# Slots without tokens at the head of a layer, and four buffers for the weighted rows of slots

## The diff under test

Slots that no token uses get the first numbers of a layer. The number `unused` is the slots of the layer less those filled; each expert's first slot is moved up by it, and the tables of order and codes are made from `slot number - unused`. The weighted rows go to four buffers `ys`: the two `yb`, and tiles 5 and 6 of `xacc`, which hold the residual until the layer's last store of a tile (`acc_out`). The copy of slot s then waits for the scatter of slot s - 4. Loops of ScalarE are unrolled so that each buffer is known when the program is made.

```diff
+YB = 4
...
+        ys = [yb[0][:, :], yb[1][:, :], xacc[:, 5, :], xacc[:, 6, :]]
...
                 nc.gpsimd.indirect_dma_start(acc_d[l][:, :], bass.IndirectOffsetOnAxis(ap=slot_i[:, s:s + 1], axis=0),
-                                             yb[s % 2][:, :], None, compute_op=ALU.add).then_inc(y_out, 16)
+                                             ys[s % YB], None, compute_op=ALU.add).then_inc(y_out, 16)
...
-            def copy_y(l, s, par, first=False):
+            def copy_y(l, s, at, first=False):
                 act.wait_ge(unit_done, U[l] + 2 * NT + s + 1)
                 if first:
-                    act.wait_ge(base_out[par], 16 * (NT // 2) * (l + 1))
+                    if at < 2:
+                        act.wait_ge(base_out[at], 16 * (NT // 2) * (l + 1))
+                    else:
+                        act.wait_ge(acc_out, 16 * NT * (l + 1))
                     act.wait_ge(slots_known, l + 1)
                 else:
-                    act.wait_ge(y_out, 16 * l * SLOTS[0] + 16 * (s - 1))
-                nc.scalar.activation(yb[par][:, :], Y[:, :], ACT.Copy, scale=slot_w[:, ds(s, 1)]).then_inc(y_copied, 1)
+                    act.wait_ge(y_out, s * 16 + 16 * (l * SLOTS[0] - YB + 1))
+                nc.scalar.activation(ys[at], Y[:, :], ACT.Copy, scale=slot_w[:, ds(s, 1)]).then_inc(y_copied, 1)
...
+                at = tabf[:, DOWNCODE, 0:NS]
+                link(nc.vector.tensor_scalar(unused[:, :], ends[:, E - 1:E], -1.0, float(NS), ALU.mult, ALU.add))
+                link(nc.vector.tensor_scalar(at, iota_s[:, 0:NS], unused[:, :], None, ALU.subtract))
+                link(nc.vector.tensor_tensor(rs, each_e(at, NS), over(ends, NS), ALU.is_gt))
...
-                link(nc.vector.tensor_scalar(rB[:, 0:NS], iota_s[:, 0:NS], ends[:, E - 1:E], None, ALU.is_le))
+                link(nc.vector.tensor_scalar(rB[:, 0:NS], at, 0.0, None, ALU.is_gt))
...
                 link(nc.vector.tensor_tensor(ntiles[:, 0:E], ends[:, 0:E], ntiles[:, 0:E], ALU.subtract))
+                link(nc.vector.tensor_scalar(ntiles[:, 0:E], ntiles[:, 0:E], unused[:, :], None, ALU.add))
```

More of the change, by code:

```diff
@@ L137, in in_slot @@
             return flat_ratio[:, K * NT * P:K * NT * (P + 2 * n)].rearrange("p (k a s) -> p k a s", k=K * NT, a=2)
+        unused = sb("unused", [P, 1])
         slot_w = sb("slot_w", [P, SM])
@@ L645, in _, with slot @@
                 u0 = U[l] + 2 * NT
-                def slot(s, par, silu_of=True, x_of=True, first=False):
+                def slot(s, k, silu_of=True, x_of=True, first=False):
+                    par = k % 2
                     here = changed(s)
@@ L658, in slot @@
                         silu(s + (u0 + 2), par)
-                    copy_y(l, s, par, first)
+                    copy_y(l, s, k % YB, first)
                 def slot_of(s, first=False):
-                    slot(s, s % 2, s + 2 < NS, s + 3 < NS, first)
+                    slot(s, s, s + 2 < NS, s + 3 < NS, first)
                 for s in range(2):
@@ L673, in _ @@
                 if l == 0:
-                    with act.Fori(0, SLOT_ROUNDS) as i:
+                    for s in range(2, 2 + 8):
+                        slot_of(s, first=s < YB)
+                        if s % 4 == 2:
+                            exps(NW // 2 + 1 + s // 4, (s // 4 + 1) % 2)
+                    with act.Fori(1, SLOT_ROUNDS) as i:
                         for k in range(8):
-                            slot(i * 8 + (2 + k), k % 2)
+                            slot(i * 8 + (2 + k), 2 + k)
                             if k % 4 == 0:
@@ L684, in _ @@
                 else:
[L685 to L689, removed]
+                    for s in range(2, 2 + YB):
+                        slot_of(s, first=s < YB)
+                    rounds = (NS - 5) // YB
+                    with act.Fori(1, rounds) as i:
+                        for k in range(YB):
+                            slot(i * YB + (2 + k), 2 + k)
+                    for s in range(2 + YB * rounds, NS):
                         slot_of(s)
@@ L873, in place_tables @@
                 over = lambda a, n: a[:, 0:E].rearrange("p (a e) -> p a e", a=1).to_broadcast([P, n, E])
-                by_slot = lambda n: iota_s[:, 0:n].rearrange("p (s a) -> p s a", a=1).to_broadcast([P, n, E])
+                each_e = lambda a, n: a[:, 0:n].rearrange("p (s a) -> p s a", a=1).to_broadcast([P, n, E])
                 counts, ntiles, ends, filled = cnt
@@ L892, in place_tables @@
                 ro = rD[:, 0:NO * E].rearrange("p (s e) -> p s e", s=NO)
-                link(nc.vector.tensor_tensor(ro, by_slot(NO), over(filled, NO), ALU.is_gt))
+                link(nc.vector.tensor_tensor(ro, each_e(iota_s, NO), over(filled, NO), ALU.is_gt))
                 link(nc.vector.tensor_reduce(rB[:, 0:NO], ro, AX.X, ALU.add))
@@ L897, in place_tables @@
                 rs = rD[:, 0:NS * E].rearrange("p (s e) -> p s e", s=NS)
-                link(nc.vector.tensor_tensor(rs, by_slot(NS), over(ends, NS), ALU.is_gt))
+                at = tabf[:, DOWNCODE, 0:NS]
+                link(nc.vector.tensor_scalar(unused[:, :], ends[:, E - 1:E], -1.0, float(NS), ALU.mult, ALU.add))
+                link(nc.vector.tensor_scalar(at, iota_s[:, 0:NS], unused[:, :], None, ALU.subtract))
+                link(nc.vector.tensor_tensor(rs, each_e(at, NS), over(ends, NS), ALU.is_gt))
                 link(nc.vector.tensor_tensor(rs, rs, over(counts, NS), ALU.mult))
```

## What the kernel has to compute

```python
x = x + _L0_ffn_ref(_L0_cond_ref(x, fside, fside, w0, u0, cond), ...)   # E = 8
x = x + _L1_ffn_ref(_L1_cond_ref(x, fside, fside, w1, u1, cond), ...)   # E = 14
# a layer's ffn, X of 2048 tokens x 512:
g = silu(einsum('td,efd->etf', X, wg))
u = einsum('td,efd->etf', X, wu)
o = einsum('etf,edf->etd', g * u, wd)
y = einsum('etd,te->td', o, combine)      # combine: two entries a token
z = (silu(X @ sg.T) * (X @ su.T)) @ sd.T  # shared
```

## Baseline

| | before |
|---|---|
| median of three runs | 1304.24 us |
| profiled execution, its own time | 1299.13 us |
| its span | 1297.1 us |
| granted TensorE clock, mean | 0.928 |
| TensorE busy | 1046.4 us (81%) |
| VectorE busy | 874.2 us (67%) |
| GpSimd busy | 565.8 us (44%) |
| ScalarE busy | 505.6 us (39%) |
| HBM read, written | 106.02 MB, 39.58 MB |
| scatters of the first, the second layer on the chain that ended last | 3.6%, 5.7% of the span |

### One profiled run, no edit

The page is one execution under the profiler, slowest core; times in us unless marked ns, Lnnn a source line. Parts: engine busy times, 40 slices in busy tenths (PEclk is TensorE's granted clock), DMA queues, the critical chain, the costliest instruction groups (busy, mean ns, idle before and its releaser), DMA issues.

```text
span 1297.1 us, 20888 instructions
## 1 busy us (share of the span) xinstructions
PE 1046.4 (81%) x6015; PEld 961.4 (74%) x6016; DVE 874.2 (67%) x1045; ACT 505.6 (39%) x767; POOL 565.8 (44%) x408
## 2 busy tenths in 40 slices
PE   1066788889969999988815999998869999999950
PEld 0056788889859889878714899997769899999840
DVE  7979999994857867696762778774854744224740
ACT  3113344243235544454442343423134644334741
POOL 7746554551024677666651345320022443434432
PEclk9998798899999999999966999999898999999975
DMA  5401101110257554464736011001257877445873
GB/s 189 155 25 40 46 29 48 50 49 25 111 181 225 128 104 83 82 184 110 189 55 223 33 58 49 34 33 49 85 173 218 227 199 207 90 87 141 249 218 41
DMA packets 49828, 146.62 MB, mean 113 GB/s; under 512 B 7248, under 2 KB 7248, under 8 KB 49744
## 3 DMA queue, kind: packets, MB, share of 16 engines
q1 hardware_dynamic: 28368, 93.19, 20.5%
q0 software_dynamic: 21376, 52.44, 20.2%
HBM read 106.02 MB, written 39.58 MB: 112 GB/s over the span
## 4 chain that ended last, share of the span: by engine, by line
PE 48%; DVE 23%; DMA 10%; issue 10%; ACT 4%; POOL 3%; ACTq 1%; DVEq 1%; POOLq 0%; SPq 0%
PE h L1143 9%; PE h L1144 9%; PE h L1145 9%; DMA out_x<-yb,slot_i 6%; PE Y L1163 5%; DVE bwd L733 5%; PE Y L1160 4%; PE Y L1159 4%; DMA x_d<-yb,slot_i 4%; DVE fwd L732 4%; DVE rec L745 3%; PE GT L1151 2%; PE XT L1134 2%; PE XT L1174 2%; PE LG L1131 2%
## 5 line engine op out<-in xcount | busy, mean ns | idle before, releaser
L1143 PE MATMUL h<-w_hi,xTh 128*128 128x352 f32 x1112 | 384.0, 345 | 42.1 <-DVE xTl L762 19.4
L1144 PE MATMUL h<-w_lo,xTh 128*128 128x352 f32 x1112 | 370.9, 334 | 0.0
L1145 PE MATMUL h<-w_hi,xTl 128*128 128x352 f32 x1112 | 369.3, 332 | 0.0
L1143 PEld LDWEIGHTS h<-w_hi,xTh 128*128 128x128 f32 x1112 | 220.7, 198 | 47.2 <-DVE xTl L762 21.5
L1144 PEld LDWEIGHTS h<-w_lo,xTh 128*128 128x128 f32 x1112 | 220.9, 199 | 0.0
L1145 PEld LDWEIGHTS h<-w_hi,xTl 128*128 128x128 f32 x1112 | 220.0, 198 | 0.0
L428 POOL DMA_INDIRECT bTs<-base_d,slot_i x84 | 100.0, 1191 | 222.2 <-DVE slot_i L968 163.4
L770 DVE TENSOR_TENSOR gTl<-GT,gTh 128x384 fp32r<-128x384 f32 x148 | 82.3, 556 | 141.9 <-ACT gTh L522 140.1
L1159 PE MATMUL Y<-w_hi,gTh 128*128 128x512 f32 x417 | 165.3, 396 | 10.5 <-ACT gTh L522 10.5
L1160 PE MATMUL Y<-w_lo,gTh 128*128 128x512 f32 x417 | 164.9, 396 | 0.0
L1163 PE MATMUL Y<-w_hi,gTl 128*128 128x512 f32 x417 | 124.1, 407 | 37.6 <-DVE gTl L770 37.6
(11 more groups left out here) (163 smaller groups left out, 1629.3 us busy)
## 6 DMA issues: line engine op xcount, KB each, us to landing
xacc_raw<-in_wts SPq DMA_DIRECT2D x60, 704.0 KB, 6.1
xacc_raw<-in_wts SPq DMA_DIRECT2D x30, 768.0 KB, 6.0
kb<-in_kt POOLq DMA_DIRECT2D x32, 256.0 KB, 3.0
base_d<-yb SPq DMA_DIRECT2D x32, 256.0 KB, 2.0
xacc_raw<-in_x SPq DMA_DIRECT2D x16, 256.0 KB, 6.6
x_d<-xacc_raw SPq DMA_DIRECT2D x16, 256.0 KB, 2.1
xacc_raw<-x_d SPq DMA_DIRECT2D x16, 256.0 KB, 9.5
out_x<-xacc_raw SPq DMA_DIRECT2D x16, 256.0 KB, 2.4
```

Of the source, the lines that this page charges most:

```text
L1143: nc.tensor.matmul(ps_[par][:, 0:F], hi, w_hi[:, at:at + F], start=(c == 0), stop=False)
L1144: nc.tensor.matmul(ps_[par][:, 0:F], hi, w_lo[:, at:at + F], start=False, stop=False)
L1145: last = nc.tensor.matmul(ps_[par][:, 0:F], lo, w_hi[:, at:at + F], start=False, stop=(c == C - 1))
```

## Measured

New time over old: 0.9841, so faster.

The changed kernel took 1280.59 us (median of four runs, 1279.62 to 1287.73) where the kernel before took 1304.86 us (four runs, 1296.48 to 1307.72). The ratio is 0.9841 with a 95% interval of 0.9801 to 0.9881: 1.6% faster, some 21 us by the ratio and 24 us by the medians. The profiled execution took 1281.26 us with a span of 1279.2 us, 17.9 us less than the span before.

A forecast was written before the change was run, and what follows sets the result against it. It took the kernel as bound by scatters to DRAM, each behind the landing of the one before, not by one engine. Second layer -24 us, first -16, 3 given back: -37, so 1267 us, range 1243 to 1289.

The forecast's parts named there:

- The tails go, and they lie on the end: Ends of both layers: scatters alone after the last slot with tokens vanish, 32 + 16.5 = 49 us, all on the ending chain.
- In the first layer, slots with tokens start where they did: First layer's head: start of slots with tokens unchanged, so most of the 16.5 us tail gain stays; about -16 us with buffers.
- In the second layer TensorE is held for about 12 us: Second layer's head: TensorE waits about 12 us behind the third scatter, then itself ends near 1260 us (998 + 39 x 6.65).
- 45 scatters from 986 us at 6.1 us each end near 1260: Second layer: the scatter chain, at an estimated 6.1 us per loaded scatter, ends near 1260 instead of 1286.8; about -24 us.
- The buffers take off a few waits in the first layer: First layer's slots: four buffers remove a few waits on scatters, counted within that layer's about -16 us.
- 3 us given back by the table and a cold clock: Three small VectorE operations in each layer and a colder TensorE clock at the head cost 3 us.

## Review

### Why the prediction was right in direction and too high by half

The main cause of the measured outcome: with the empty slots first, the scatters that ran alone behind the last slot with tokens (28.9 us in the first layer, 33.8 in the second, from the last copy to the last scatter) shrank to 6.6 and 13.0 us; and four fifths of what that gave was lost at the heads, where the copy of the first slot with tokens came 22.1 and 12.5 us later behind the routing, as the empty slots pass first. With no empty slots in the second layer at all its head was 42.7 us, as long as before the change (42.6). The four buffers turned the balance: the order alone took only 0.6% off (ratio 0.9941), the buffers alone nothing (1.001), both together 1.6%. By the ratios that is 7.7 us for the order, 0 for the buffers, 21 for both.

- **The prediction took 1267 us, 37 us less; measured were 24 us less by the medians (1280.59).** Direction and range (1243 to 1289) held.
- **The tails go, and they lie on the end.** Right. The forecast was 49 us; 43.1 went. It read six and three empty slots from the chain of scatters; there were five and four. Of the six scatters from 1254.51 to 1286.8 us the first two still carried tokens, and the last of the five empty ones left only at 1287.58 us; in the first layer the chain shows the last three of four. The second layer's tail did not shrink to one scatter but to 13.0 us, as the scatters lag behind TensorE while the last experts' weights load.
- **In the first layer, slots with tokens start where they did.** This is the step that failed. They started 22.1 us later. Of that, 6.1 us went when the empty slots' scatters were left out, since GpSimd's products for the wkv stand behind them; 6.0 us went when the second expert's split was moved from slot 0 to the first slot with tokens; 9.6 us went with both edits. Both edits left 12.5 us. In that trace TensorE's first matmul of a slot with tokens starts 31.6 us behind the routing's matmuls, against 17.1 before the change: the four empty slots cross the engines' queues first, with wkv work among them, and are not free as the forecast had it. TensorE then also waits 1.8 us for VectorE, which does wkv work (3.7 us in the changed kernel). The first layer gave 8.7 us instead of 16.
- **In the second layer TensorE is held for about 12 us.** The size was right (12.5 us), the reason was not. It was put on the third scatter; without the empty slots' scatters the head kept 54.7 of 55.1 us. With no empty slots in the layer it was back at 42.7. The forecast's first copy at 998 us and its end of TensorE's work near 1257 us agree with the trace (998.34 and 1256.75), the first by luck, as what it hung on was not the cause.
- **45 scatters from 986 us at 6.1 us each end near 1260.** Three errors, which partly hid each other. The first scatter left at 974.0, as an empty slot has no matmuls to wait for. From there to the last at 1269.7 they took 6.7 us each on average, at times waiting for copies (from about 1173 to 1195 us TensorE set the pace), at the end 7.3 us each under the weight loads (1203.59 to 1269.71, nine of them). And the 1286.8 us that the end was set against is the landing of the last scatter but one. The last left at 1287.58; with 4.8 us for its landing, an estimate from the one before it, the same sum gives 32 us and not some 26, of which the forecast took 24. The second layer gave 16.4 us.
- **The buffers take off a few waits in the first layer.** Right for the first layer, and left out for the second. The stretch from first to last copy fell by 8.5 us in the first layer; there the buffers alone took off 2.9 us and the order alone 3.6. It fell by 8.1 us in the second layer. Buffers alone shortened the second layer's stretch by as much (8.5 us) and left the end where it was, because the chain of scatters behind it was then what ended the layer. Only with the tail gone does the stretch count.
- **3 us given back by the table and a cold clock.** The three new operations of the table take 0.6 us in each layer. The colder clock shows in the first layer, where the first 72 matmuls for slots with tokens took 15.4 us instead of 13.7, and not in the second, where they took 13.2 instead of 16.1. But the parts outside the slots grew by 7.3 us. Between the two tile sums around the making of the tables 15.9 us went by on VectorE instead of 14.1 in the first layer (1.1 us of it a wait for TensorE's counts) and 20.3 instead of 19.5 in the second. The rest lies in the first layer's turns. The variants of the changed kernel, whose work up to there is the same within one small operation, reach the routing's matmuls at 360.6 to 366.7 us, so it can't be charged to the change; why they differ stays open.

What stays open too: in the first layer no run took away all empty slots, so that the 12.5 us left there is what remains after two edits, and its cause is argued from the trace, not isolated.

### What to carry to other kernels

Work that does nothing is not free at the head of a pipeline: an empty slot still crosses every in-order queue, so ask what stands in those queues with it (weight splits, side work, waits for a store) and not only what its own arithmetic costs. Here moving the idle slots from the tail to the head paid by what the tail had serialised (43.1 us), less what they held up at the head (34.6 us). More buffers in front of a serial chain of stores were worth nothing while that chain ended the program, and more than the reordering alone once it didn't; try the two together, and measure each alone to know which it was.

### What the runs showed of the hardware

A scatter that adds 256 KB into DRAM landed 4.9 us after its issue in the median and 10.2 us at most in the changed kernel. The Trainium skill, page "DMA: Bandwidth & Descriptors", section "Anatomy of one DMA", fits a DMA issued from GpSimd as 2.0 us plus its bytes over 436 GB/s; an estimate by that fit is 2.6 us. Even the shortest landing here, 4.4 us, is well above it, so for a scatter that adds row by row the measurement decides.

VectorE's small operation `rec<-rec` (the larger of each element and 1e-8, 128 x 512) is 0.42 us in the median and took 2.71 us at the first layer's head. The source-line view of the changed kernel and its timeline (VectorE, then the GpSimd sum inside that time) show it:

```profile
L757 DVE TENSOR_SCALAR rec<-rec x32: 417/420/2710, 18.6 to 857.4; 128x512 f32<-128x512 f32 x32
```

```profile
422.77 2.71 DVE L757 TENSOR_SCALAR rec<-rec 128x512 f32<-128x512 f32 x1
...
423.33 1.85 POOL L418 TENSOR_TENSOR fwd<-fwd,eukv 128x512 f32<-128x512 f32 x1
```

The Trainium skill, page "GPSIMD Engine Reference", section "Specifications", says that GpSimd shares its SBUF interfaces with VectorE, with contention where VectorE runs in a 2-port perf mode or has two SBUF inputs. This trace agrees: VectorE's operation ended 0.30 us behind GpSimd's. The other traces bear it out. In the kernel before, the same operation beside the same GpSimd sum took 2.05 us at 573.78 us, and at 421.67 us, where only the issue of a gather ran beside it, 0.41 us. No view shows the mode that VectorE ran in.
